# Graph attention on eight cores: head outputs under separate zero-padded weights, evacuated full-height

## The edit

`dt` gets 192 columns for each pair of heads instead of 128: head 0, 64 columns of zeros, head 1. The zeros are written once at the start. A weighing matmul now takes one head's 30 weight columns, with 128 stationary columns that start at column 0 (head 0, zeros) or 64 (zeros, head 1). Both heads accumulate into the same 30 output columns, so all 128 partitions hold what `u` needs, and one ScalarE instruction for each pair moves it out, two in a step instead of four. The matmuls are 128 a step instead of 64, with half the moving columns each.

```diff
--- before.py
+++ after.py
@@ -201,8 +201,8 @@
         rr = sb("rr", [P, 2, TILES * HEADS], F32)
 
 
-        after_rows = B * PAIRS * (S_WIDTH + NPAD) + PAIRS * GROUPS * 32 + 2 * TILES * HEADS * 32 - B * METHODS * N
-        plan_rank = [("rows", (B * METHODS, N), F32), ("for_d_and_e", (after_rows,), F32), ("cblk", (3, SPLIT), F32),
+        after_rows = B * PAIRS * (S_WIDTH + NPAD) + PAIRS * GROUPS * 32 + 2 * TILES * HEADS * 32 + 3 * TILES * PAIRS * 3 * HEAD // 2 - B * METHODS * N
+        plan_rank = [("rows", (B * METHODS, N), F32), ("for_d_e_dt", (after_rows,), F32), ("cblk", (3, SPLIT), F32),
                      ("ends", (6,), F32), ("low", (3,), F32), ("ends_b", (B,), F32), ("spread", (P,), F32),
                      ("lo", (3,), F32), ("range", (3,), F32), ("quot", (3,), F32),
                      ("rec", (3,), F32), ("xh", (3,), F32), ("xl", (3,), F32), ("qh", (3,), F32), ("ql", (3,), F32),
@@ -218,7 +218,7 @@
         sink = w_up_area[:].rearrange("p s n -> p (s n)").bitcast(BF16)[:, 0:sum(N - P * (jb + 1) for jb in range(NB))]
         plan_graph = [("sorted_t", (B, PAIRS, S_WIDTH), F32), ("centre_t", (B, PAIRS, NPAD), F32),
                       ("d", (2, PAIRS, GROUPS * 32), F16), ("e", (2, TILES * HEADS, 32), F32),
-                      ("u", (2, PAIRS, COLS), F32), ("dt", (3, TILES, PAIRS * P), F16),
+                      ("dt", (3, TILES, PAIRS * 3 * HEAD), F16), ("u", (2, PAIRS, COLS), F32),
                       ("shifted", (TILES * HEADS, ROWS), F32),
                       ("et", (2, TILES * HEADS, 32), F32), ("a_hi", (2, TILES * HEADS, 32), F16),
                       ("a_lo", (2, TILES * HEADS, 32), F16), ("h", (COLS,), F32)]
@@ -340,7 +340,7 @@
         LB = [(L, b) for L in range(2) for b in range(B)]
         feats_in = (feats0, feats1)
         feats_out = (feats1, feats2)
-        N_SET = 8
+        N_SET = 9
         JOBS = B * METHODS
 
 
@@ -492,7 +492,8 @@
         def _(pool):
 
             to_set = ((ones[:], 1.0), (eps[:], EPS), (w_nb[:, 0], 0.0), (w_ce[:, 0], 0.0), (centre[:, N:], 0.0),
-                      (followers[:], 0.0), (G["d"].rearrange("p a b c -> p (a b c)"), 0.0), (G["e"][:, :, :, ROWS:32], 0.0))
+                      (followers[:], 0.0), (G["d"].rearrange("p a b c -> p (a b c)"), 0.0), (G["e"][:, :, :, ROWS:32], 0.0),
+                      (over(G["dt"][:, 0, 0, HEAD:], [[3 * HEAD, 3 * TILES * PAIRS], [1, HEAD]]), 0.0))
             assert N_SET == len(to_set)
             for area, value in to_set:
                 pool.memset(area, value).then_inc(constants_set, 1)
@@ -722,8 +723,9 @@
                     act.wait_ge(differences_turned, base + t + 1)
                     if base + t >= 3:
                         act.wait_ge(weighed, base + t - 2)
-                    n = PAIRS * P * tiles(t)
-                    act.activation(G["dt"][:, t % 3].rearrange("p a c -> p (a c)")[:, 0:n], turned_ps[:, 0, :].bitcast(F16)[:, 0:n],
+                    n = PAIRS * tiles(t)
+                    act.activation(over(G["dt"][:, t % 3, 0, 0:], [[3 * HEAD, n], [2 * HEAD, 2], [1, HEAD]]),
+                                   turned_ps[:, 0, :].bitcast(F16)[:, 0:P * n].rearrange("p (a h c) -> p a h c", h=2, c=HEAD),
                                    ACT.Copy).then_inc(turned_moved, 1)
 
 
@@ -770,13 +772,10 @@
                         act.wait_ge(weighed, base + t + 1)
                         if base + t >= 2:
                             act.wait_ge(convolved, base + t - 1)
-                    for hh in range(2):
-                        rows = slice(HEAD * hh, HEAD * (hh + 1))
-                        c0 = 2 * ROWS * TILES * q + ROWS * hh
-                        ins = act.activation(
-                            over(G["u"][rows, par, q, :], [[ROWS, STRIPS], [ROWS * STRIPS, tiles(t)], [1, ROWS]]),
-                            over(weighed_ps[rows, 0, c0:], [[512, STRIPS], [2 * ROWS, tiles(t)], [1, ROWS]]),
-                            ACT.Copy)
+                    ins = act.activation(
+                        over(G["u"][:, par, q, :], [[ROWS, STRIPS], [ROWS * STRIPS, tiles(t)], [1, ROWS]]),
+                        over(weighed_ps[:, 0, ROWS * TILES * q:], [[512, STRIPS], [ROWS, tiles(t)], [1, ROWS]]),
+                        ACT.Copy)
                     ins.then_inc(weighed_moved, 1)
 
 
@@ -1050,15 +1049,16 @@
                             pe.wait_ge(weights_low, base + t + 1)
                         for q in range(PAIRS):
                             for tile in range(tiles(t)):
-                                for g in range(STRIPS):
-                                    rows = slice(32 * g, 32 * g + ROWS)
-                                    o0 = 2 * ROWS * (TILES * q + tile)
-                                    blk = HEADS * tile + 2 * q
-                                    ins = pe.matmul(weighed_ps[:, g, o0:o0 + 2 * ROWS],
-                                                    G["dt"][rows, t % 3, tile, P * q:P * (q + 1)],
-                                                    G[a][rows, par, blk:blk + 2, 0:ROWS],
-                                                    start=(n + q + tile == 0), stop=(n == 1), tile_position=(32 * g, 0),
-                                                    skip_group_check=True)
+                                for hh in range(2):
+                                    for g in range(STRIPS):
+                                        rows = slice(32 * g, 32 * g + ROWS)
+                                        o0 = ROWS * (TILES * q + tile)
+                                        d0 = 3 * HEAD * q + HEAD * hh
+                                        ins = pe.matmul(weighed_ps[:, g, o0:o0 + ROWS],
+                                                        G["dt"][rows, t % 3, tile, d0:d0 + P],
+                                                        G[a][rows, par, HEADS * tile + 2 * q + hh, 0:ROWS],
+                                                        start=(n + q + tile + hh == 0), stop=(n + hh == 2),
+                                                        tile_position=(32 * g, 0), skip_group_check=True)
                     ins.then_inc(weighed, 1)
```

## The computation

```python
allf = jnp.stack(per_method, axis=-1)[..., perm]   # centre, neighbour - centre; 4 methods
x16 = allf.reshape(B * N, k, total).astype(jnp.float16).astype(jnp.float32)
qh = x16.reshape(B * N, k, nheads, headdim)          # headdim 64, k = 10
scores = jnp.einsum('bihd,bjhd->bhij', qh, qh) / np.float32(np.sqrt(headdim))
attn = jax.nn.softmax(scores, axis=-1)
out = jnp.einsum('bhij,bjhd->bihd', attn, qh).reshape(B * N, k, total)
fused = out @ W_lin.T + b_lin
...
h1 = jnp.einsum('oc,bnkc->bonk', W_conv1, g1)
feats1 = _lrelu(_instance_norm(h1, (2, 3))).max(axis=-1)
```

## The kernel as it stood

| | before |
|---|---|
| device time, median of 3 | 458.85 us (458.44 to 459.05) |
| span of the profiled execution, slowest core | 456.6 us |
| spans of the eight cores | 449.8 to 456.6 us |
| TensorE busy | 342.6 us (75%), 8067 instructions |
| VectorE busy | 337.1 us (74%), 851 |
| ScalarE busy | 300.7 us (66%), 556 |
| GpSimd busy | 215.6 us (47%), 201 |

### Profiler output for the unedited kernel

One profiled execution on the slowest core, in us unless ns is written; L12 is line 12 of the kernel. 1 busy time (PEld: TensorE's weight loads), 2 busy tenths in 40 slices (PEclk: granted clock), 3 DMA queues, 4 the chain that ended last, 5 costly groups with the idle time before them and its releaser, 6 DMA issues.

```text
span 456.6 us, 18291 instructions; the slowest of 8 cores (449.8 to 456.6 us)
## 1 busy us (share of the span) xinstructions
PE 342.6 (75%) x8067; PEld 200.3 (44%) x8067; DVE 337.1 (74%) x851; ACT 300.7 (66%) x556; POOL 215.6 (47%) x201
## 2 busy tenths in 40 slices
PE   0320389698877888879979758787878788978986
PEld 0220359444444444534954324443434433344554
DVE  5999995678999899887045538887787864847675
ACT  2146171359999999993233659999999996024641
POOL 2074130437888666530022647888888863101410
PEclk9999989999999999999997879988989898999989
DMA  6200304710000000001439950000000000005030
GB/s 120 94 1 2 97 1 68 191 48 4 4 4 5 3 4 4 4 4 17 79 87 321 329 191 4 4 4 1 4 4 3 4 26 2 0 1 181 4 93 6
DMA packets 15439, 23.13 MB, mean 51 GB/s; under 512 B 4128, under 2 KB 7680, under 8 KB 15360
## 3 DMA queue, kind: packets, MB, share of 16 engines
q1 hardware_dynamic: 13552, 20.60, 15.9%
q10 hardware_dynamic: 1808, 1.36, 1.5%
HBM read 19.78 MB, written 0.08 MB: 43 GB/s over the span
## 4 chain that ended last, share of the span: by engine, by line
ACT 28%; PE 26%; DVE 23%; issue 17%; SPq 3%; POOL 2%; DMA 1%; ACTq 0%; DVEq 0%; POOLq 0%
ACT work L776 9%; ACT work L726 5%; PE weighed_ps L983 3%; PE conv_ps L972 3%; SPq L452 3%; ACT scores_ps L733 3%; ACT work L788 3%; PE conv_ps L1080 2%; PE conv_ps L1073 2%; DVE w_qkv L1418 2%; PE scores_ps L1020 2%; ACT w_qkv L704 2%; DVE w_qkv L1416 2%; ACT work L740 2%; PE turned_ps L1032 2%
## 5 line engine op out<-in xcount | busy, mean ns | idle before, releaser
L540 POOL TENSOR_TENSOR work<-work 128x480 f16<-128x480 f32 (+1 forms) x88 | 88.1, 1023 | 61.2 <-DVE work L1557 33.9
L776 ACT ACTIVATE work<-weighed_ps 64x480 f32<-64x480 f32 (+1 forms) x176 | 97.3, 553 | 6.8 <-PE weighed_ps L1057 5.7
L556 POOL TENSOR_TENSOR work<-work 128x512 f16<-128x512 f32 (+1 forms) x44 | 50.5, 1148 | 67.8 <-ACT work L740 67.8
L1073 PE MATMUL conv_ps<-work,w_nb 128*128 128x480 f32 (+1 forms) x88 | 48.1, 630 | 33.5 <-ACT work L788 33.5
L726 ACT ACTIVATE work<-turned_ps 128x1024 f16<-128x1024 f16 (+1 forms) x44 | 44.2, 1004 | 19.5 <-PE turned_ps L1032 18.6
L1618 DVE TENSOR_REDUCE mx<-scores_ps 128x16 f32<-128x480 f32 (+1 forms) x44 | 28.2, 640 | 37.8 <-PE scores_ps L1020 37.6
L1080 PE MATMUL conv_ps<-work,w_nb 128*128 128x480 f32 (+1 forms) x88 | 49.8, 650 | 0.0
L518 POOL TENSOR_TENSOR w_qkv<-w_qkv 128x512 bf16<-128x512 f32 x28 | 33.6, 1204 | 21.1 <-ACT w_qkv L704 19.9
L1020 PE MATMUL scores_ps<-work 64*32 64x30 f16 x2816 | 35.0, 175 | 7.6 <-issue 7.5
L1057 PEld LDWEIGHTS weighed_ps<-work 30*128 30x128 f16 x2752 | 26.6, 96 | 29.9 <-issue 29.7
L1020 PEld LDWEIGHTS scores_ps<-work 64*32 64x32 f16 x2816 | 24.6, 91 | 33.1 <-issue 28.7
(11 more groups left out here) (279 smaller groups left out, 683.4 us busy)
## 6 DMA issues: line engine op xcount, KB each, us to landing
w_qkv<-w_q SPq DMA_DIRECT2D x2, 2048.0 KB, 20.2
marks_area<-w_o SPq DMA_DIRECT2D x2, 2048.0 KB, 23.8
work<-key_scratch SPq DMA_DIRECT2D x4, 512.0 KB, 4.5
work<-feats SPq DMA_DIRECT2D x32, 64.0 KB, 2.5
w_up_area<-w_a SPq DMA_DIRECT2D x1, 2048.0 KB, 12.1
w_qkv<-w_a SPq DMA_DIRECT2D x1, 2048.0 KB, 10.6
w_qkv<-w_k SPq DMA_DIRECT2D x1, 1024.0 KB, 9.0
w_qkv<-w_v SPq DMA_DIRECT2D x1, 1024.0 KB, 11.8
```

Of the source, the lines that this page charges most:

```text
L540: ins = pool.tensor_tensor(over(G["d"][:, slot, g, 32 * first:], [[32, n // GROUP], [K, GROUP], [1, K]]), over(G["sorted_t"][:, b, g, cols ...
L556: pool.tensor_tensor(G["a_lo"][:, 1 - par, blocks], G["et"][:, 1 - par, blocks], G["a_hi"][:, 1 - par, blocks], ALU.subtract).then_inc(wei ...
L776: ins = act.activation(over(G["u"][rows, par, q, :], [[ROWS, STRIPS], [ROWS * STRIPS, tiles(t)], [1, ROWS]]), over(weighed_ps[rows, 0, c0: ...
L1073: pe.matmul(to, w_nb[:, L, 0, :], G["u"][:, par, 0, 0:n * K], start=True, stop=False)
```

## On the chip

New time over old: 1.073, so slower.

The changed kernel takes 493.16 us (491.9 to 495.9, median of four), against 458.95 us before (median of four, one more than in the table above): ratio 1.073 (1.071 to 1.076). It is 34 us slower; the forecast was 14 us faster.

A forecast was written before the change was run, and what follows sets the result against it. ScalarE bounds the kernel before; afterwards the limit moves, with 5.2 us a step taken in both layers. Gains of 10 and 2 us (layer 1) and 3 us (layer 0), less up to 1 us zeroing, give 445 us, range 438 to 452 us.

The forecast's parts named there:

- ScalarE sets the pace, and dropping two of its four copies a step relieves it: Layers 0 and 1: full-height copies still cost 0.55 us each, so ScalarE loses 1.1 us a step.
- The doubled matmuls add 0.6 us a step and TensorE has room for that: Weighing: 128 small matmuls instead of 64 add 0.6 us; layer 1's TensorE goes from 4.7 to 5.3 us a step.
- The case named for a slower kernel: Weighing: zero-padded columns make a matmul cost twice as much, weighing takes 2.8 us, kernel about 491 us; chance of slower 0.07.
- The forecast's size for ScalarE's relief: ScalarE falls to 4.8 us a step in layer 1 and 4.3 us in layer 0; whole kernel 14 us less.
- 16 steps of 5.38 us: Layer 0: ScalarE's 144 instructions, at nine a step, were read as 16 steps of 5.38 us in 86 us.
- the forecast's 5.2 us a step: Step time taken after the change in both layers: 0.7 us less in layer 1, 0.2 us less in layer 0.
- VectorE's 80.53 us: Layer 0: VectorE's busy time in 86 us, taken to allow 5.03 us a step.

## Review

### Why the prediction was wrong

**The main cause.** The change adds 64 matmuls with their weight loads to a step, and TensorE can't be fed its instructions that fast. They come in packets of 16,384 bytes, 128 load-and-multiply pairs. After a stop for one, the next packet started 1.2 us after TensorE went on, took 1.1 us, and TensorE used it 1.4 us later: some 3.7 us for each 128 pairs. With 206 pairs a step that is about 206/128 times 3.7, or 6.0 us; layer 0's steps went from 5.00 to 6.02 us. With 142 pairs it is 4.1 us, below the 5.00 us that ScalarE and VectorE then set. The stalls at packet borders grew from 19.5 to 48.6 us, and the time by 34 us. Splitting the matmuls and changing nothing else took 507.3 us, against 459.0 us; moving the output in full-height copies and changing nothing else (the upper half then holds another head's product, at the same sizes) took 427.3 us. So the split costs 66 us on top of the cheaper copies; the stalls, 11.7 us in that kernel, grew by 37 us of it, and the rest isn't divided further here.

**ScalarE sets the pace, and dropping two of its four copies a step relieves it.** Right. A 128x480 copy took 559 ns where the 64x480 one took 553 ns, ScalarE's busy time fell by 50 us, and the turned-differences copy stayed at 1.02 us with its new layout. The relief by itself was worth 32 us. Part of that, at most 8 us, may be the clock, which was at its lower level for 14 us in the two loops instead of 29 us.

**The doubled matmuls add 0.6 us a step and TensorE has room for that.** This step failed. As execution the term was about right: 128 of them took 1.19 us in one go, where 64 took 0.69 us. But the sum counted only TensorE's busy time and left out what brings it its instructions. It gave a step of 5.2 us; 6.0 us was measured in layer 0 and 6.3 us in layer 1. That execution wasn't the limit is shown by two runs. With the 64 small matmuls of the low halves of the weights out of each step and two 480-column matmuls more in, for about the same execution, the changed kernel took 429.6 us. With these two wide matmuls added and no small one removed it took 495.0 us, 2 us more for 26 us of execution, of which the clock can have given back at most 7 us. A third run bears on issue time. With full-height copies and only half of the split the kernel took 445.7 us, 18 us more than the 427.3 us without the split, for 0.3 us more issue time a step (13 us over 44 steps). Had issue time been what counts, even these 13 us should have hidden for the most part, as 0.6 us more of wide matmuls a step did in the 429.6 us kernel, 2 us above the 427.3 us. In these three kernels the clock was full in layer 0's loop behind its first step, but for 3.4 us on one core.

**The case named for a slower kernel.** It was that a matmul costs twice as much, because its zero-padded columns are a second full weight load. It gave 491 us, near the measured 493 us by luck, since the reason is wrong. The unit cost of a matmul did not double; the stream paused at packet borders. The zero columns, which were blamed, are absent from the kernel that only splits, and it was the slowest.

**The forecast's size for ScalarE's relief.** It was too small, not too large, for two reasons in layer 0. First, the step was misread: nine ScalarE instructions a step were assumed, which made 16 steps of 5.38 us in 86 us. The turned-differences copies there number 17, and a step took 5.00 us over the whole loop; so the forecast's 5.2 us a step was no gain, and VectorE's 80.53 us were 4.7 us a step and not 5.03 us. The sum also counted 16 of the loop's 22 steps. Second, VectorE's busy time was taken as a floor, but it held instructions stretched by their moment: a 128x1024 compare took 1.34 us while GpSimd's subtraction of 1.23 us ran, and 0.46 us with the copies changed, when it only touched the subtraction's end. Thirteen such compares in the 86 us went from 11.4 to 5.9 us, 0.3 us a step. The step went to 4.50 us. So with the full-height copies alone the time came out below the forecast's range of 438 to 452 us, and with the split above it.

**The clock's part.** It is secondary. Before, the clock was full in layer 0's loop behind its first step; after, four or five spells of 3.4 us at the lower level (1.2 GHz) followed long stops on seven of the eight cores, 15 us in all, which can cost at most half of that, 8 us, in a loop that grew by 21 us, from 105.0 to 126.4 us (medians). On the eighth core, core 7, no spell fell behind the first step, and its loop still grew from 104.4 to 121.3 us. With half of the split, the loop slowed from 4.50 to 4.87 us a step with the clock full on all cores but one. In layer 1's loop, which grew by 12 us, the time at the lower level hardly changed: 27.8 us before, 29.7 us after. What the clock cost there isn't separated further, as no run held it at one level.

The Trainium skill, "Runtime: NRT & Kernel Launch", section "Instruction fetch mechanics", says that engines fetch instructions sequentially in blocks of 16 KiB, 256 instructions. The trace agrees: packets of 16,384 bytes, stops 127 or 128 pairs apart. The Trainium skill holds in the same section that the fetch is hidden because dispatch is slower than the fill. The trace of this case differs: 256 instructions were issued in about 1.2 us where a packet was there and came once in 3.7 us. The Trainium skill also gives TensorE room for 2,048 instructions there; here, after a stop, a new packet started only once TensorE had gone on, and no deeper lead was seen. The measurement decides.

### What to carry to other kernels

Count instructions as a stream with a rate of its own: where a stage issues many small matmuls, divide its load-and-multiply pairs by 128 and multiply by the 3.7 us measured here, and compare that with the step (142 pairs gave 4.1 us, below the step; 206 gave 6.0 us, and became the step). Halving the moving columns of a matmul and doubling their number doubles this cost, even when the engine's busy time has room. In a profile it shows as idle time put down to "issue" in the middle of a loop of identical matmuls, and as the count of packets in the instruction queue.

### What the runs showed of the hardware

- TensorE's instructions arrive in packets of 16,384 bytes; the median packet took 1.1 us, and starts were 3.3 us apart at the closest, 3.7 to 3.8 us on average where layer 0's loop was held up by them (23 in 86 us in the changed kernel).
- The kernel before already stopped 32 times at packet borders (median of the cores), 19.5 us in all; its packets came every 4.50 us in layer 0, so they did not pace it.
- With the convolution's columns halved the granted clock in layer 0's stretch was 0.66 instead of 0.96, and TensorE's busy time did not fall (73.15 and 72.56 us). All eight cores had it (0.66 to 0.74), but in a single execution, so that the fewer columns lowered the clock is likely and not shown.
- VectorE's 16-bit compare of 1024 columns took 1.24 us on average beside a GpSimd subtraction of 128x512 (47 of them) and 0.46 us with little or nothing beside it (105).
